# Shared tap products for neighbouring tiles of an audio tower, and the batch's inverse square root as a power on GpSimd

## The chip, the cores and the metric

One core of a Trainium2 chip runs the whole kernel. The metric is device time in microseconds: the median of the runs.

## The reference

64 recordings of 20,000 samples pass through seven 1-D convolutions (128 channels; kernel 10 stride 5, then four of kernel 3 stride 2, then two of kernel 2 stride 2). After each, a layer norm over the 128 channels and an exact GELU. Then come a final norm and a projection to 192 features, an attention without softmax over the 62 tokens of a recording, and two layers of routed experts. All of it is float32.

```python
CONVS = [(128, 10, 5)] + [(128, 3, 2)] * 4 + [(128, 2, 2)] * 2
...
for w, g, b, s in zip(conv_ws, ln_gs, ln_bs, strides):
    h = _conv1d(h, w, s)
    h = jnp.swapaxes(h, -2, -1)
    h = _fp32_layernorm(h, g, b)      # (x - mu) * rsqrt(var + 1e-5) * g + b, over 128 channels
    h = jnp.swapaxes(h, -2, -1)
    h = jax.nn.gelu(h, approximate=False)
...
h = h + _L0_attn_ref(_layernorm(h, axis=-1), ...)
h = h + _L0_ffn_ref(_layernorm(h, axis=-1), ...)
```

So output t of a layer with kernel 3 and stride 2 is w0 x[2t] + w1 x[2t+1] + w2 x[2t+2], each w a 128 x 128 matrix.

## The kernel before

A pass of the main loop takes two recordings, and 32 passes follow one another as a software pipeline; the routed experts run after the last. Positions are split by residue, so that a tile of a layer is 128 channels by 500 columns (2 x 250), and a pass computes 18 tiles of layers 1 to 7 in the order of `SLOTS`, with layer 0, its own norm and the attention in between. TensorE makes a tile tap by tap in PSUM (two banks in turn); the weights are centred, so that the mean is zero already. ScalarE squares the tile and copies it to SBUF; TensorE sums the squares over the channels; after six tiles VectorE works out the inverse square root of 128 x 125 variances with Newton steps and splits it into three bf16 parts. Eight slots after a tile was made, TensorE spreads its factor over the channels, VectorE multiplies, and ScalarE applies the GELU. The order of the work is one list that every engine walks through in its own queue, so that an engine that waits at one entry does not go on to the next. After the last pass an ending of six steps finishes what the pipeline still holds.

Of the kernel before, what the change touches and what calls it, by code (L numbers as in the profile page):

```python
# [7 lines left out]
ALU = mybir.AluOpType  # L8
ACT = mybir.ActivationFunctionType
F32 = mybir.dt.float32  # L10
I32 = mybir.dt.int32
# [44 lines left out]
SLOTS = [(1, 0), (1, 1), (1, 2), (2, 2), (1, 3), (1, 4), (2, 3), (1, 5), (4, 0), (1, 6), (1, 7), (7, 0),  # L56
         (2, 0), (3, 0), (2, 1), (6, 0), (3, 1), (5, 0)]
NS = len(SLOTS)
AT = {x: k for k, x in enumerate(SLOTS)}
SPREAD = {4: N, 5: 2 * T5, 6: 2 * T6, 7: 2 * T6}  # L60
# [6 lines left out]
DEPTH = 5  # L67
YCOPIES = 9
ATT = 9
GROUPS = 4  # L70

EXTRA = {0: "z", 1: "s", 2: "b", 3: "a0", 4: "l0 e0 e1", 5: "e2 e3 a1", 6: "a2", 7: "", 8: "l1 e4 e5", 9: "e6 e7 a3",
         10: "a4", 11: "l2 e8 e9", 12: "e10 e11 a5", 13: "a6", 14: "", 15: "l3 e12 e13", 16: "e14 e15 a7", 17: "a8"}
KINDS = {"z": "zmm", "s": "psum", "b": "pbc", "l": "l0", "e": "l0_gelu", "a": "att"}


LAST = [[(2, 2), (2, 3), (7, 0), (6, 0), (4, 0)], [(3, 0), (3, 1), (7, 0), (5, 0)], [(4, 0), (6, 0)],
        [(5, 0), (7, 0)], [(6, 0)], [(7, 0)]]  # L80
NLAST = sum(len(x) for x in LAST)
# [8 lines left out]
def order(first, last, with_next):  # L90

    out = []
    for s in range(NS):
        out.append(("taps", s))
        if s >= LAG or not first:
            out.append(("bcast", s - LAG))
        if s >= 1 or not first:
            out.append(("colsum", s - 1))
            if s % BATCH == 0:
                out.append(("newton", s // BATCH - 1))  # L100
        out.append(("conv", s))
        for word in EXTRA[s].split():
            what, n = KINDS[word[0]], int(word[1:] or 0)
            if what == "att" or with_next:
                out.append((what, n))
    return out


def finish_order():

    out = [("taps", NS), ("bcast", NS - LAG), ("colsum", NS - 1), ("newton", NB - 1), ("conv", NS),
           ("taps", NS + 1), ("bcast", NS - LAG + 1), ("colsum", NS), ("conv", NS + 1), ("colsum", NS + 1)]
    passes = [[] for _ in LAST]
    for step, slots in ((0, 1), (1, 2), (2, 3), (4, 4)):
        passes[step] = [(slots, k) for k in range(ATT)]
    at = NS
    for step, slots in enumerate(LAST):
        end = at + len(slots)
        todo = list(passes[step])
        if step == 0:  # L120
            out += [("bcast", k) for k in range(NS - LAG + 2, NS)]
        for k in range(at + 2 if step == 0 else at, end):
            out += [("taps", k), ("conv", k)]
            out += [("att", todo.pop(0))] if todo else []
            out.append(("colsum", k))
        out.append(("newton", NB + step))
        out += [("att", todo.pop(0)) for _ in range(min(len(todo), 3))]
        for k in range(at, end):
            out.append(("bcast", k))
            out += [("att", todo.pop(0))] if todo else []  # L130
        out += [("att", x) for x in todo]
        at = end
    return out + [("att", (5, k)) for k in range(ATT)]


def batch_of(k):

    if k < NS:
        return k // BATCH, k % BATCH, BATCH
    at = NS  # L140
    for step, slots in enumerate(LAST):
        if k < at + len(slots):
            return NB + step, k - at, len(slots)
        at += len(slots)


def slot_of(k):
    return SLOTS[k % NS] if k < NS else [x for step in LAST for x in step][k - NS]


def made(layer, t, k):

    if k < NS:
        return AT[layer, t] if AT[layer, t] <= k - (LAG + 1) else AT[layer, t] - NS
    return max(x for x in range(k) if slot_of(x) == (layer, t))


def audio_tower(nc, xt, w0, wc, aff, projw, projb, wqkv, bq, bkv, wproj, bproj, wr, br, w1, b1, w2, b2,
                ident, center, ones, onesc, gmask, rmask, mmask, amask, valid, bmask, tri, iota, ids, select, partm,
                xs_dram, yc_dram, yu_dram, out):  # L160
    with ExitStack() as ctx:
# [6 lines left out]
        def sem(name):  # L168
# [4 lines left out]
        ps_l = psum("ps_l", [P, 3, 512])  # L173
# [4 lines left out]
        l0_banks = [ps_a, ps_l[:, 0, :], ps_l[:, 1, :], ps_l[:, 2, :]]  # L178

        up_banks = [ps_l[:, 0:2, :], ps_y]  # L180
        out_banks = [ps_r, ps_l[:, 2, :]]
# [27 lines left out]
        views = {"wcv": (P, NTAP, C), "center_sb": (P, P), "w0c": (P, HALF, PITCH), "w0t": (XR, P),  # L209
                 "w0r": (XR, 2, P), "projw_sb": (P, C2), "projb_sb": (P, C2), "wqkv_sb": (P, 2, 3 * C2),  # L210
                 "bkv_sb": (P, 2 * C2), "wproj_sb": (P, 2, C2), "bproj_sb": (P, C2), "xnorm": (XR, 2, N),
                 "vv": (P, BLK), "y0": (P, BLK), "na": (P, BLK), "nb": (P, BLK), "c2": (P, BLK), "d2": (P, BLK),
# [5 lines left out]
        EXTRA_WORK = 4 * 2 * XR - 2 * N  # L218
        n_work = (8 + YCOPIES) * N + EXTRA_WORK
# [19 lines left out]
        wproj_sb, bproj_sb, xnorm, nt = view("wproj_sb"), view("bproj_sb"), view("xnorm"), view("nt")  # L239
# [10 lines left out]
        prod = work[0:XR, (6 + YCOPIES) * N:(8 + YCOPIES) * N].rearrange("p (a n) -> p a n", a=2)  # L250
        prx = work[:, (6 + YCOPIES) * N:n_work]
# [20 lines left out]
        h2 = sb("h2", [P, NT, C2])  # L272
        x2 = sb("x2", [P, NT, C2])
        lg = sb("lg", [P, NT, 2 * NE])
        x2_flat = x2[:].rearrange("p j n -> p (j n)")
        h2_flat = h2[:].rearrange("p j n -> p (j n)")
        lg_flat = lg[:].rearrange("p j n -> p (j n)")
# [10 lines left out]
        ycopy_done = sem("ycopy_done")  # L288
        colsum_ready = sem("colsum_ready")
# [77 lines left out]
        half = COMMON // 2  # L367
        BITS = 27
        STEPS = 11
# [4 lines left out]
        yu = w1_all[:, 0:PAIRS * C2].rearrange("p (j n) -> p j n", j=PAIRS)  # L374

        @block.sync
        def _(sp):
# [84 lines left out]
            for q in range(4):  # L462
                sp.wait_ge(mixed_u, (q + 1) * 8)
                for b in range(2):
                    sp.dma_start(out[8 * q:8 * q + 8, b, :, :].rearrange("j t n -> t j n"),
                                 h2[PAD6 * b:PAD6 * b + T6, DEPTH + 8 * q:DEPTH + 8 + 8 * q, :]).then_inc(stored, 16)
            sp.wait_ge(stored, 16 * 8)
# [4 lines left out]
        def _(pool_e):  # L472
# [15 lines left out]
            def body(i):  # L488
                for k in (0, 6):
                    token_rstd(i, k)  # L490

            with pool_e.Fori(0, PAIRS + DEPTH) as i:
                body(i)
# [4 lines left out]
            for u in range(2):  # L498
                pool_e.wait_ge(placed, u + 1)
                for j in range(PAIRS):  # L500
                    nc.gpsimd.indirect_dma_start(xs_dram, offset(ap=dest[:, u, j:j + 1], axis=0), x2[:, DEPTH + j, :],
                                                 None).then_inc(scattered[u], 16)
# [4 lines left out]
            for j in range(PAIRS):  # L507
                nc.gpsimd.indirect_dma_start(x2[:, DEPTH + j, :], None, yc_dram,
                                             offset(ap=src[:, 0, j:j + 1], axis=0)).then_inc(gathered_c, 16)
# [10 lines left out]
        def _(act):  # L520
# [44 lines left out]
            def body(i, first=False, last=False, with_next=True):  # L565
                for what, k in order(first, last, with_next):
                    if what == "conv":
# [5 lines left out]
                    elif what == "att":  # L573
                        attention(i, k)
# [9 lines left out]
            body(PAIRS - 1, last=True, with_next=False)  # L584
            for what, k in finish_order():
                if what == "conv":
# [22 lines left out]
        def _(dve):  # L609
# [14 lines left out]
            for _ in range(2):  # L624
                nc.vector.memset(spare(), 0.0).then_inc(ycopy_done, 1)
# [4 lines left out]
            nc.vector.tensor_tensor(wcv[:], wcv[:], wmean[:].unsqueeze(2).to_broadcast([P, NTAP, C]),  # L630
                                    ALU.subtract).then_inc(w_center, 1)
# [9 lines left out]
            LINK0 = links[0]  # L641
            ATT_LINKS = 7

            def rsqrt(i):


                n = [0]
# [6 lines left out]
                then(nc.vector.tensor_scalar(v, ps_l[0:BLK, 2, 0:4 * 2 * HALF], EPS, EPS, ALU.add, ALU.max))  # L654
                then(nc.vector.tensor_scalar(y.bitcast(I32), v.bitcast(I32), -0.5, float(0x5F3759DF), ALU.mult, ALU.add))
                then(nc.vector.tensor_tensor(a, y, y, ALU.mult))
                then(nc.vector.tensor_tensor(c, a, v, ALU.mult))
                then(nc.vector.tensor_scalar(d, c, 0.375, -1.25, ALU.mult, ALU.add))
# [723 lines left out]
```

## Time and profile before

| | |
|---|---|
| time, median of 2 runs | 3062.66 us (3062.16 to 3063.16) |
| the profiled execution's own time | 3063.12 us |
| its span | 3061.3 us |
| TensorE busy | 2741.0 us (90%) |
| weight loads busy (beside the matmuls) | 1536.7 us (50%) |
| VectorE busy | 1312.3 us (43%) |
| ScalarE busy | 1453.0 us (47%) |
| GpSimd busy | 181.0 us (6%) |
| mean granted TensorE clock | 0.946 |

The span is that of the core's first to last instruction. A busy time is the time in which at least one instruction of that engine was under way. A clock of 1.00 is the higher of TensorE's two levels. The rows of a stretch give the engine's busy microseconds in it and the number of instructions (x...).

### The profile page before, as it was taken

The page shows a single profiled execution, that of the slowest core. Times are in us where ns is not written, and L with a number is a line of the kernel's source. Part 1 is how long each engine was busy: PE and PEld are TensorE (multiplying, and loading weights), DVE is VectorE, ACT ScalarE, POOL GpSimd, SP SyncE. Part 2 cuts the span into 40 slices and gives each one's busy share as a digit, 9 for nine tenths or more (in the row PEclk, how much of TensorE's full clock was granted, in tenths as well). Part 3 has the DMA queues.
Part 4 walks back from the last instruction along what each step waited for, and adds up shares of the span by engine and source line. Part 5 has one row for each costly group of instructions (what it writes and reads, how often), then busy time and mean ns, then how long its engine had stood idle before and what let it go on. Part 6 is the DMA issues. An engine that isn't in the chain of part 4 may idle for free.

```text
span 3061.3 us, 51156 instructions
## 1 busy us (share of the span) xinstructions
PE 2741.0 (90%) x16516; PEld 1536.7 (50%) x16517; DVE 1312.3 (43%) x3802; ACT 1453.0 (47%) x2667; POOL 181.0 (6%) x216
## 2 busy tenths in 40 slices
PE   4999999999999999999999999999999863599970
PEld 2444444444444444444444444444444432589970
DVE  2444444444444444444444444444444444463341
ACT  1455555555555555555555555555555320123320
POOL 1000000000000000000000000000000000303412
PEclk8999999999999999999999999999999865699995
DMA  4000000000000000000000000000000003212212
GB/s 124 5 5 6 6 5 4 4 4 4 4 4 4 4 4 4 4 4 4 4 4 4 4 4 4 4 5 6 6 0 1 1 0 110 81 37 79 81 45 67
DMA packets 59427, 57.63 MB, mean 19 GB/s; under 512 B 12504, under 2 KB 55352, under 8 KB 59264
## 3 DMA queue, kind: packets, MB, share of 16 engines
q1 hardware_dynamic: 53248, 44.59, 5.3%
q0 software_dynamic: 6144, 12.59, 1.4%
q8 instruction: 20, 0.33, 0.0%
q14 instruction: 15, 0.12, 0.0%
HBM read 35.61 MB, written 21.53 MB: 19 GB/s over the span
## 4 chain that ended last, share of the span: by engine, by line
issue 83%; PE 10%; POOL 2%; DVE 1%; SPq 1%; DMA 1%; POOLq 0%; DVEq 0%; ACT 0%
PE ps_r L1271 2%; PE ps_l L1271 2%; PE ps_l L1261 1%; PE ps_l L1262 1%; PE ps_y L1261 1%; PE ps_y L1262 1%; POOL pool L514 1%; POOL trs L486 1%; SPq L424 0%; DMA pool<-in_w 0%; PE ps_a L1235 0%; SPq L425 0%; PE ps_v L1251 0%; POOL pool L475 0%; PE ps_v L1252 0%
## 5 line engine op out<-in xcount | busy, mean ns | idle before, releaser
L1123 PE MATMUL ps_y<-pool 128*128 128x500 f32 (+2 forms) x3264 | 1557.7, 587 | 13.5 <-ACT pool L561 10.6
L561 ACT ACTIVATE pool<-pool,aff_sb 128x500 f32<-128x500 f32 (+2 forms) x555 | 428.3, 772 | 890.2 <-DVE pool L759 890.1
L1123 PEld LDWEIGHTS ps_y<-pool 128*128 128x128 f32 x3264 | 542.1, 191 | 522.4 <-issue 461.7
L759 DVE TENSOR_TENSOR pool<-pool,ps_r 128x500 f32<-128x500 f32 (+1 forms) x591 | 360.5, 610 | 836.5 <-PE ps_r L1148 832.8
L549 ACT ACTIVATE pool<-ps_y 128x500 f32<-128x500 f32 (+1 forms) x591 | 308.8, 523 | 73.2 <-PE ps_y L1123 73.2
L1148 PEld LDWEIGHTS ps_r<-parts,select_sb 128*128 128x128 bf16 x2364 | 169.7, 97 | 288.5 <-issue 271.4
L551 ACT ACTIVATE pool<-ps_y 128x500 f32<-128x500 f32 (+1 forms) x591 | 313.5, 530 | 0.0
L542 ACT ACTIVATE pool<-ps_l,aff_sb 128x500 f32<-128x500 f32 x384 | 281.1, 772 | 0.0
L1137 PE MATMUL ps_v<-pool,mean_sb 128*32 128x125 f32 (+2 forms) x4728 | 234.8, 270 | 23.7 <-ACT pool L549 23.7
L1148 PE MATMUL ps_r<-parts,select_sb 128*128 128x125 bf16 (+2 forms) x2364 | 215.4, 213 | 13.8 <-DVE parts L748 8.3
L486 POOL TENSOR_TENSOR trs<-tv,mhalf 128x1 f32<-128x1 f32 x74 | 40.7, 550 | 2514.9 <-DVE tv L686 2514.9
L1086 PE MATMUL ps_a<-pool 32*128 32x500 f32 x256 | 143.6, 641 | 9.9 <-ACT pool L542 8.6
L1086 PE MATMUL ps_l<-pool 32*128 32x500 f32 x768 | 145.4, 641 | 0.0
L1137 PEld LDWEIGHTS ps_v<-pool,mean_sb 128*32 128x32 f32 x4728 | 93.4, 108 | 88.7 <-ACT pool L549 33.1
L542 ACT ACTIVATE pool<-ps_a,aff_sb 128x500 f32<-128x500 f32 x128 | 98.4, 768 | 50.9 <-PE ps_l L1086 50.9
L601 ACT ACTIVATE pool<-ps_l 128x512 f32<-128x512 f32 (+1 forms) x62 | 30.4, 491 | 152.3 <-PE ps_l L1262 150.1
L601 ACT ACTIVATE pool<-ps_y 128x512 f32<-128x512 f32 (+1 forms) x62 | 30.5, 491 | 132.9 <-PE ps_y L1262 132.9
L1261 PE MATMUL ps_y<-pool 128*128 128x128 f32 x372 | 75.1, 284 | 6.6 <-DVE pool L969 6.6
L1072 PEld LDWEIGHTS ps_l<-id_sb,pool 125*128 125x128 f32 x512 | 61.2, 196 | 35.2 <-DVE pool L664 35.2
L1072 PE MATMUL ps_l<-id_sb,pool 125*128 125x125 f32 x512 | 67.3, 286 | 10.1 <-DVE pool L664 10.1
L1261 PE MATMUL ps_l<-pool 128*128 128x128 f32 x372 | 74.1, 281 | 1.4 <-DVE pool L969 1.4
L1262 PE MATMUL ps_y<-pool 65*128 65x128 f32 x372 | 74.3, 282 | 0.0
(224 smaller groups left out, 2843.0 us busy)
## 6 DMA issues: line engine op xcount, KB each, us to landing
pool<-in_xt SPq DMA_DIRECT2D x480, 19.5 KB
xs_dram<-zrow SPq DMA_DIRECT2D x31, 192.0 KB, 2.8
pool<-xs_dram SPq DMA_DIRECT2D x62, 96.0 KB
pool<-in_w SPq DMA_DIRECT2D x8, 576.0 KB
yc_dram<-pool SPq DMA_DIRECT2D x34, 96.0 KB
pool<-in_w SPq DMA_DIRECT2D x8, 384.0 KB
out_dram<-h SPq DMA_DIRECT2D x8, 372.0 KB
yu_dram<-pool SPq DMA_DIRECT2D x28, 96.0 KB
```

The costliest lines, as they stand in the source:

```text
L542: nc.scalar.activation(act0[:, r, :, 0:Q], act_in, ACT.Gelu, bias=aff_sb[:, 1, 0:1], scale=aff_sb[:, 0, 0:1]).then_inc(l0_gelu, 1)
L549: nc.scalar.activation(sq[:, k % 2, 0:n], ps_y[:, k % 2, 0:n], ACT.Square).then_inc(sq_done, 1)
L551: nc.scalar.activation(ycp[:, k % YCOPIES, 0:n], ps_y[:, k % 2, 0:n], ACT.Identity).then_inc(ycopy_done, 1)
L561: nc.scalar.activation(dst, src, ACT.Identity if layer == 7 else ACT.Gelu, bias=aff_sb[:, 1, layer:layer + 1], scale=aff_sb[:, 0, layer:la ...
L759: nc.vector.tensor_tensor(nrm[:, k % 2, 0:n], ycp[:, k % YCOPIES, 0:n], ps_r[:, 0:n], ALU.mult).then_inc(norm_done, 1)
L1072: last = mm(ps_l[0:XR, h, j * BLK:(j + 1) * BLK], prx[0:BLK, m * XR:(m + 1) * XR], id_sb[0:BLK, 0:BLK], start=True, stop=True)
L1086: last = mm(l0_banks[q][:, 0:N], w0r[rows, j % 2, :], xnorm[rows, h, :], start=True, stop=True)
L1123: last = mm(ps_y[:, k % 2, 0:n].rearrange("p (b q) -> p b q", b=2), wcv[:, TAP0[layer] + tap, :], rows[tap], start=(tap == 0), stop=(tap = ...
L1137: last = mm(ps_v[QUAD * j:QUAD * (j + 1), 0:w], mean_sb[:, hot:hot + QUAD], sq[:, k % 2, j * w:(j + 1) * w], start=(row == 0), stop=(row = ...
L1148: last = mm(ps_r[:, j * w:(j + 1) * w], select_sb[:, j * BATCH + row, :], parts[:, batch % NB, 0:w], start=True, stop=True)
L1261: mm(at_f, w1_cur[k][:, 0, f * P:(f + 1) * P], xt_ch[k][:, 0, :], start=True, stop=False)
L1262: last = mm(at_f, w1_cur[k][0:CB + 1, 1, f * P:(f + 1) * P], xt_ch[k][0:CB + 1, 1, :], start=False, stop=True)
```

## The change

Layers 1 to 3 are worked in units of two neighbouring tiles. With S = (w0 + w2) x[2t+2], made once into its own bank, the two outputs are w1 x[2t+1] + w0 (x[2t] - x[2t+2]) + S and w1 x[2t+3] + w2 (x[2t+4] - x[2t+2]) + S. VectorE makes the two differences ahead (`differences`); ScalarE copies S to SBUF (`share`); VectorE adds it to each bank while it takes the tile to SBUF (`add_shared`); ScalarE squares the tile from SBUF. Layers 4 to 7 stay single tiles, now in the bank of S. The list of work is divided into smaller entries (`odd`, `mid`, `even`, `second`, `square`), with the preparation of layer 0, the statistics and the token norms cut into pieces that stand at named places in a unit (`EXTRA`). VectorE's Newton steps for a batch's inverse square root go; GpSimd raises the 128 x 125 variances to the power -0.5 in one instruction (`slot_rstd`). The pipeline is four passes deep instead of five (`DEPTH`), the ending is ordered anew (`LAST`, `finish_order`), the results of a pass lie in a ring (`place`), and the final store is cut into 16 pieces instead of eight. Semaphore counts and buffers follow. The core of the diff:

```diff
+UNITS = [(1, 0), (2, 0), (2, 2), (4, 0), (6, 0), (1, 2), (1, 4), (1, 6), (3, 0), (5, 0), (7, 0)]
+TURN = {1: 0, 2: 1, 3: 1, 4: 2, 5: 2, 6: 3, 7: 3}
+LAST = [[(2, 0), (2, 2), (4, 0), (6, 0)], [(3, 0), (5, 0), (7, 0)], [(4, 0), (6, 0)], [(5, 0), (7, 0)],
+        [(6, 0)], [(7, 0)]]
+PAIRED = 3
+def slots_of(unit):
+    layer, t = unit
+    return [(layer, t), (layer, t + 1)] if layer <= PAIRED else [unit]
...
-DEPTH = 5
+DEPTH = 4
...
+EXTRA = {0: {"first": "z", "early": "c-2 c-1 n-0 n-1", "mid": "a4"},
+         1: {"early": "n-2", "even": "c0 c1", "half": "y", "late": "s"},
+         2: {"early": "q0", "even": "c2 c3", "mid": "q1 a5", "last": "q2"},
+         3: {"first": "a6", "mid": "c4 c5 n00", "last": "n01 b"},
+         4: {"mid": "x6 n02"},
+         5: {"early": "c6 a7", "half": "w", "even": "c7"},
+         6: {"half": "a8", "even": "c8 c9", "mid": "a0"},
+         7: {"early": "x0", "half": "c10 c11 n10", "mid": "n11"},
+         8: {"half": "n12", "even": "c12 c13", "mid": "a1"},
+         9: {"mid": "c14 a2 c15"},
+         10: {"mid": "a3"}}
...
-def order(first, last, with_next):
+def order(first, with_next):
     out = []
-    for s in range(NS):
-        out.append(("taps", s))
-        if s >= LAG or not first:
-            out.append(("bcast", s - LAG))
-        if s >= 1 or not first:
-            out.append(("colsum", s - 1))
-            if s % BATCH == 0:
-                out.append(("newton", s // BATCH - 1))
-        out.append(("conv", s))
-        for word in EXTRA[s].split():
-            what, n = KINDS[word[0]], int(word[1:] or 0)
-            if what == "att" or with_next:
-                out.append((what, n))
+    def extra(u, where):
+        for word in EXTRA[u].get(where, "").split():
+            what, arg = KINDS[word[0]], word[1:]
+            before = arg[0:1] == "-" or what in ("att", "ln") and int(arg) >= LATE_ATT
+            if before and first or what in PREP and not with_next:
+                continue
+            if what == "newton":
+                out.append((what, (-1 if before else int(arg[0]), int(arg[1]))))
+            else:
+                out.append((what, int(arg or 0)))
+    def bcast(k):
+        if k >= 0 or not first:
+            out.append(("bcast", k))
+    evictions = []
+    for u, unit in enumerate(UNITS):
+        k = UNIT_AT.index(u)
+        extra(u, "first")
+        if unit[0] <= PAIRED:
+            out.append(("odd", k))
+            extra(u, "early")
+            out.append(("mid", k))
+            extra(u, "half")
+            out += evictions + [("even", k)]
+            extra(u, "even")
+            bcast(k - LAG)
+            extra(u, "mid")
+            out.append(("second", k))
+            extra(u, "late")
+            evictions = []
+            if u in L0_AFTER and with_next:
+                out.append(("l0", L0_AFTER[u]))
+                evictions = [("l0_gelu", n) for n in range(GROUPS * L0_AFTER[u], GROUPS * (L0_AFTER[u] + 1))]
+            out += evictions[:2] + [("square", k + 1)]
+            evictions = evictions[2:]
+            bcast(k + 1 - LAG)
+        else:
+            bcast(k - LAG)
+            extra(u, "mid")
+            out += evictions + [("single", k)]
+            evictions = []
+        extra(u, "last")
     return out
...
+        def tile(layer, r):
+            src = {1: act0, 2: act1, 3: act2}[layer]
+            R = {1: 16, 2: 8, 3: 4}[layer]
+            return src[:, r % R, :, r // R:r // R + Q]
+        def wide(a):
+            return a.rearrange("p (b q) -> p b q", b=2)
...
+            def slot_rstd(i, batch):
+                Bn = i * NB + batch
+                pool_e.wait_ge(stat_seq, Bn * STEPS + 1)
+                nc.gpsimd.tensor_tensor(rstd, vv, mhalf[:, 0:1].to_broadcast([P, BLK]), ALU.pow).then_inc(rstd_ready, 1)
+            def body(i, first=False):
+                if not first:
+                    slot_rstd(i, -1)
+                    token_rstd(i - 1, 6)
+                slot_rstd(i, 0)
+                token_rstd(i, 0)
+                slot_rstd(i, 1)
...
+            def share(i, k):
+                act.wait_ge(shared_ready, i * (NP // 2) + added_before(k) // 2 + 1)
+                if not (isinstance(i, int) and i * NP + added_before(k) == 0):
+                    act.wait_ge(added, i * NP + added_before(k))
+                nc.scalar.activation(shared, ps_c[:, 0:N], ACT.Identity).then_inc(c_done, 1)
             def squares(i, k):
                 T = i * NS + k
-                n = SPREAD.get(slot_of(k)[0], N)
-                act.wait_ge(y_ready, T + 1)
-                nc.scalar.activation(sq[:, k % 2, 0:n], ps_y[:, k % 2, 0:n], ACT.Square).then_inc(sq_done, 1)
-                act.wait_ge(norm_done, T + 1)
-                nc.scalar.activation(ycp[:, k % YCOPIES, 0:n], ps_y[:, k % 2, 0:n], ACT.Identity).then_inc(ycopy_done, 1)
+                layer, _ = slot_of(k)
+                n = SPREAD.get(layer, N)
+                if layer > PAIRED:
+                    act.wait_ge(y_ready, T + 1)
+                    act.wait_ge(norm_done, T + 1)
+                    nc.scalar.activation(ycp[:, k % YCOPIES, 0:n], ps_c[:, 0:n], ACT.Identity).then_inc(c_done, 1)
+                    act.wait_ge(c_done, i * NU + unit_at(k) + 1)
+                else:
+                    act.wait_ge(added, i * NP + added_before(k) + 1)
+                if not (isinstance(T, int) and T < 2):
+                    act.wait_ge(summed, T - 1)
+                nc.scalar.activation(sq[:, k % 2, 0:n], ycp[:, k % YCOPIES, 0:n], ACT.Square).then_inc(sq_done, 1)
...
+            by_tap = wcv[:, 0:3 * PAIRED, :].rearrange("p (l t) c -> p l t c", t=3)
+            nc.vector.tensor_tensor(wmid, by_tap[:, :, 0, :], by_tap[:, :, 2, :], ALU.add).then_inc(w_center, 1)
...
-            def statistics(i, batch):
+            def statistics(i, batch, piece):
                 Bn = i * NB + batch
-                n = [0]
+                n = [4 * piece]
                 def then(ins):
                     n[0] += 1
                     ins.then_inc(stat_seq, 1)
                     dve.wait_ge(stat_seq, Bn * STEPS + n[0])
                 b = batch % NB
-                dve.wait_ge(colsum_ready, Bn + 1)
-                then(ts(vv, ps_v[:, 0:BLK], EPS, None, ALU.add))
-                then(ts(y0.bitcast(I32), vv.bitcast(I32), -0.5, float(0x5F3759DF), ALU.mult, ALU.add))
-                then(tt(na, y0, y0, ALU.mult))
-                then(tt(nb, na, vv, ALU.mult))
-                then(stt(na, nb, -10.0 / 3.0, nb, ALU.add, ALU.mult))
-                then(stt(d2, na, 5.0, y0, ALU.add, ALU.mult))
-                then(stt(na, d2, -0.5 * 0.375 ** 3, d2, ALU.mult, ALU.mult))
-                then(tt(c2, na, vv, ALU.mult))
-                stt(high[:], c2, 1.5 * 0.375, d2, ALU.add, ALU.mult)
-                then(stt(rstd, c2, 1.5 * 0.375, d2, ALU.add, ALU.mult))
-                stt(second[:], high[:], partm_sb[:, 0:1], rstd, ALU.mult, ALU.add)
-                then(stt(rest, high[:], partm_sb[:, 0:1], rstd, ALU.mult, ALU.add))
-                last = stt(parts[:, b, :], second[:], partm_sb[:, 1:2], rest, ALU.mult, ALU.add)
-                n[0] += 1
-                assert n[0] == STEPS
-                last.then_inc(stat_seq, 1)
+                if piece == 0:
+                    dve.wait_ge(summed, i * NS + batch_end(batch))
+                    ts(vv, ps_v[:, 0:BLK], EPS, None, ALU.add).then_inc(stat_seq, 1)
+                elif piece == 2:
+                    n[0] = 1
+                    dve.wait_ge(rstd_ready, Bn + 1)
+                    then(nc.vector.tensor_copy(high[:], rstd))
+                    stt(second[:], high[:], partm_sb[:, 0:1], rstd, ALU.mult, ALU.add)
+                    then(stt(rest, high[:], partm_sb[:, 0:1], rstd, ALU.mult, ALU.add))
+                    last = stt(parts[:, b, :], second[:], partm_sb[:, 1:2], rest, ALU.mult, ALU.add)
+                    n[0] += 1
+                    assert n[0] == STEPS
+                    last.then_inc(stat_seq, 1)
+            def differences(i, k):
+                layer, t = slot_of(k)
+                at_d = diff_place(k)
+                pairs_at = [x for x in range(-NS, k) if PAIR_TILES[x % NS if x < NS else x] % 2 == 0
+                            and slot_of(x)[0] <= PAIRED and diff_place(x % NS if x < 0 else x) == at_d]
+                if not isinstance(i, int) or i * NS + pairs_at[-1] >= 0:
+                    dve.wait_ge(y_ready, i * NS + pairs_at[-1] + 2)
+                counts = [source(layer, 2 * t + d, k) for d in (0, 2, 4)]
+                if layer == 1:
+                    dve.wait_ge(l0_gelu, i * RES0 + max(counts))
+                elif not isinstance(i, int) or i * NS + max(counts) > 2:
+                    dve.wait_ge(gelu_done, i * NS + max(counts))
+                for a in range(2):
+                    nc.vector.tensor_tensor(wide(diff[:, at_d, a, :]), tile(layer, 2 * t + 4 * a), tile(layer, 2 * t + 2),
+                                            ALU.subtract).then_inc(diff_ready, 1)
+            def add_shared(i, k, first):
+                dve.wait_ge(y_ready, i * NS + k + 1)
+                dve.wait_ge(c_done, i * NU + unit_at(k) + 1)
+                dve.wait_ge(norm_done, i * NS + k + 1)
+                nc.vector.tensor_tensor(ycp[:, k % YCOPIES, :], ps_y[:, 0 if first else 1, 0:N], shared,
+                                        ALU.add).then_inc(added, 1)
...
+            def product(bank, w, rows, start, stop):
+                return mm(wide(bank), w, rows, start=start, stop=stop)
+            def odd(i, k):
                 layer, t = slot_of(k)
-                if layer == 1:
-                    last = max((2 * t + d - 1) % RES0 for d in range(3))
-                    pe.wait_ge(l0_gelu, i * RES0 + last + 1)
-                    return
-                sources = {2: [(2 * t + d) % 8 for d in range(3)], 3: [(2 * t + d) % 4 for d in range(3)], 4: [0, 1]}
-                last = max(made(layer - 1, x, k) for x in sources.get(layer, [0]))
+                need(i, layer, 2 * t + 1, k)
+                if not isinstance(i, int) or i * NP + added_before(k) > 0:
+                    pe.wait_ge(added, i * NP + added_before(k) - 1)
+                product(ps_y[:, 0, 0:N], wcv[:, TAP0[layer] + 1, :], tile(layer, 2 * t + 1), True, False)
+            def middle(i, k, evicted):
+                layer, t = slot_of(k)
+                need(i, layer, 2 * t + 2, k)
+                c_free(i, k, evicted)
+                product(ps_c[:, 0:N], wmid[:, layer - 1, :], tile(layer, 2 * t + 2), True, True).then_inc(shared_ready, 1)
+            def c_free(i, k, evicted):
+                if not isinstance(i, int) or i * NU + unit_at(k) > 0:
+                    pe.wait_ge(c_done, i * NU + unit_at(k))
+                pe.wait_ge(l0_gelu, evicted)
+            def even(i, k):
+                layer, t = slot_of(k)
+                pe.wait_ge(diff_ready, i * NP + added_before(k) + 1)
+                product(ps_y[:, 0, 0:N], wcv[:, TAP0[layer], :], wide(diff[:, diff_place(k), 0, :]),
+                        False, True).then_inc(y_ready, 1)
+            def second(i, k):
+                layer, t = slot_of(k)
+                need(i, layer, 2 * t + 3, k)
+                if not isinstance(i, int) or i * NP + added_before(k) > 0:
+                    pe.wait_ge(added, i * NP + added_before(k))
+                product(ps_y[:, 1, 0:N], wcv[:, TAP0[layer] + 1, :], tile(layer, 2 * t + 3), True, False)
+                pe.wait_ge(diff_ready, i * NP + added_before(k) + 2)
+                product(ps_y[:, 1, 0:N], wcv[:, TAP0[layer] + 2, :], wide(diff[:, diff_place(k), 1, :]),
+                        False, True).then_inc(y_ready, 1)
```

In the new list the letters in `EXTRA` stand for: z and s the two products of layer 0's statistics, y and q their VectorE pieces, b its broadcast, w the normalised samples, c a tile's column sum, n a batch's statistics (batch, piece), a attention step, x token norm.

## Rows read from the trace of the kernel before

**Rows 1.** Stretches: one pass; each engine's busy us (instructions), clock, DMA share, GB/s.
```profile
1010.97:1084.38 73.41, 71.69 (x431) 35.93 (x427) 32.45 (x90) 41.23 (x78) 1.10 (x2) 1.00 0.02 4
```

**Rows 2.** Timeline in one pass: start us, duration us, engine, line, operation, count.
```profile
1053.56 2.78 PE L1123 MATMUL ps_y<-pool 128*128 128x500 f32 x6
...
1056.85 1.11 PE L1123 MATMUL ps_y<-pool 128*128 128x500 f32 x2
```

**Rows 3.** Groups by line, 500 to 2000 us: busy us, mean ns | idle before, releaser.
```profile
L759 DVE TENSOR_TENSOR pool<-pool,ps_r 128x500 f32<-128x500 f32 x306 | 205.7, 672 | 461.6 <-PE ps_r L1148 461.6
...
L551 ACT ACTIVATE pool<-ps_y 128x500 f32<-128x500 f32 x306 | 176.6, 577 | 0.0
...
L486 POOL TENSOR_TENSOR trs<-tv,mhalf 128x1 f32<-128x1 f32 x41 | 22.6, 550 | 1477.9 <-DVE tv L686 1477.9
...
L740 DVE SCALAR_TENSOR_TENSOR pool<-pool 128x125 f32<-128x125 f32 x61 | 17.7, 291 | 2.1
```

More of the change, by code:

```diff
@@ L65 @@
 NB = NS // BATCH
-DEPTH = 5
+DEPTH = 4
 YCOPIES = 9
 ATT = 9
+LATE_ATT = 4
 GROUPS = 4
[L74 to L81, printed above, removed]
+L0_AFTER = {5: 0, 6: 1, 7: 2, 8: 3}
+PREP = ("zmm", "prod", "psum", "rsqrt", "pbc", "xnorm")
+EXTRA = {0: {"first": "z", "early": "c-2 c-1 n-0 n-1", "mid": "a4"},
[10 rows of a table added]
+KINDS = {"z": "zmm", "y": "prod", "s": "psum", "q": "rsqrt", "b": "pbc", "w": "xnorm", "a": "att", "x": "ln",
+         "n": "newton", "c": "colsum"}
 def tile_of(n):
@@ L109, in finish_order, with unit_steps @@
+def unit_steps(k):
+    if slot_of(k)[0] > PAIRED:
+        return [("single", k)]
+    return [("odd", k), ("mid", k), ("even", k), ("second", k), ("square", k + 1)]
 def finish_order():
[L111 to L115, printed above, removed]
@@ L133, in finish_order, with att, all_of @@
-    return out + [("att", (5, k)) for k in range(ATT)]
+    out = []
+    def att(n, k):
+        out.append(("att", (n, k)))
+        if k in (0, 6):
+            out.append(("ln", (n, k)))
+    def all_of(batch):
+        return [("newton", (batch, x)) for x in range(3)]
+    a = NS
+    out += [("bcast", a - 8), ("bcast", a - 7), ("colsum", a - 2), ("colsum", a - 1)] + all_of(NB - 1)
+    att(0, 4)
+    out += unit_steps(a) + [("bcast", a - 6), ("bcast", a - 5), ("colsum", a), ("colsum", a + 1)]
@@ new lines, in finish_order @@
+    att(0, 5)
+    out += [("bcast", a - 4), ("bcast", a - 3)]
+    att(0, 6)
+    out += unit_steps(a + 2) + [("bcast", a - 2), ("bcast", a - 1), ("colsum", a + 2), ("colsum", a + 3)]
+    att(0, 7)
+    out += unit_steps(a + 4) + unit_steps(a + 5) + [("colsum", a + 4), ("colsum", a + 5)] + all_of(NB)
+    todo = [(0, 8)] + [(1, k) for k in range(ATT)]
+    passes = 1
+    for step, units in enumerate(LAST):
+        slots = [x for unit in units for x in slots_of(unit)]
+        if step:
+            k = a
+            for unit in units:
+                out += unit_steps(k)
+                if todo:
+                    att(*todo.pop(0))
+                out += [("colsum", x) for x in range(k, k + len(slots_of(unit)))]
+                k += len(slots_of(unit))
+            out += all_of(NB + step)
+        for _ in range(min(len(todo), 2)):
+            att(*todo.pop(0))
+        for k in range(a, a + len(slots)):
+            out.append(("bcast", k))
+            if slot_of(k)[0] == 7:
+                passes += 1
+                todo += [(passes, x) for x in range(ATT)]
+            elif todo:
+                att(*todo.pop(0))
+        a += len(slots)
@@ L136, in batch_of @@
+    for x in todo:
+        att(*x)
+    return out
 def batch_of(k):
@@ L140, in batch_of, with batch_end, added_before, unit_at @@
     at = NS
[L141 to L144, printed above, removed]
+    for step, units in enumerate(LAST):
+        n = sum(len(slots_of(unit)) for unit in units)
+        if k < at + n:
+            return NB + step, k - at, n
+        at += n
+def batch_end(batch):
+    if batch < NB:
+        return (batch + 1) * BATCH
+    return NS + sum(len(slots_of(unit)) for step in LAST[:batch - NB + 1] for unit in step)
 def slot_of(k):
-    return SLOTS[k % NS] if k < NS else [x for step in LAST for x in step][k - NS]
+    return SLOTS[k % NS] if k < NS else ENDING[k - NS]
 def made(layer, t, k):
     if k < NS:
-        return AT[layer, t] if AT[layer, t] <= k - (LAG + 1) else AT[layer, t] - NS
+        return AT[layer, t] - NS * (TURN[layer + 1] - TURN[layer])
     return max(x for x in range(k) if slot_of(x) == (layer, t))
+def added_before(k):
+    return PAIR_TILES[k] if k >= 0 else PAIR_TILES[k + NS] - NP
+def unit_at(k):
+    return UNIT_AT[k] if k >= 0 else UNIT_AT[k + NS] - NU
 def audio_tower(nc, xt, w0, wc, aff, projw, projb, wqkv, bq, bkv, wproj, bproj, wr, br, w1, b1, w2, b2,
@@ L287, in audio_tower @@
         sq_done = sem("sq_done")
-        ycopy_done = sem("ycopy_done")
-        colsum_ready = sem("colsum_ready")
+        shared_ready = sem("shared_ready")
+        c_done = sem("c_done")
+        added = sem("added")
+        diff_ready = sem("diff_ready")
+        summed = sem("summed")
         stat_seq = sem("stat_seq")
@@ L486, in token_rstd @@
                 nc.gpsimd.tensor_tensor(trs[:], tv[:], mhalf[:, 0:1], ALU.pow).then_inc(trstd_ready, 1)
[L488 to L493, printed above, removed]
+            def slot_rstd(i, batch):
[9 more added lines that the diff above has]
+                slot_rstd(i, 1)
+            body(0, first=True)
+            with pool_e.Fori(0, PAIRS - 1) as j:
+                body(j + 1)
+            for what, k in finish_order():
+                if what == "newton" and k[1] == 0:
+                    slot_rstd(PAIRS - 1, k[0])
+                elif what == "att" and k[1] in (0, 6):
+                    token_rstd(PAIRS - 1 + k[0], k[1])
             pool_e.wait_ge(cleared, 16 * TILES // 2)
@@ L563, in finish, with body @@
                                      scale=aff_sb[:, 0, layer:layer + 1]).then_inc(gelu_done, 1)
-            def body(i, first=False, last=False, with_next=True):
-                for what, k in order(first, last, with_next):
-                    if what == "conv":
+            def body(i, first=False, with_next=True):
+                for what, k in order(first, with_next):
+                    if what == "mid":
+                        share(i, k)
+                    elif what in ("even", "single", "square"):
                         squares(i, k)
@@ L583, in _ @@
                 body(j + 1)
-            body(PAIRS - 1, last=True, with_next=False)
+            body(PAIRS - 1, with_next=False)
             for what, k in finish_order():
-                if what == "conv":
+                if what == "mid":
+                    share(PAIRS - 1, k)
+                elif what in ("even", "single", "square"):
                     squares(PAIRS - 1, k)
@@ L756, in normalise, with body @@
                 dve.wait_ge(bcast_ready, T + 1)
                 dve.wait_ge(gelu_done, T + 1)
-                dve.wait_ge(ycopy_done, T + 3)
+                if layer > PAIRED:
+                    dve.wait_ge(c_done, i * NU + unit_at(k) + 1)
+                else:
+                    dve.wait_ge(added, i * NP + added_before(k) + 1)
                 nc.vector.tensor_tensor(nrm[:, k % 2, 0:n], ycp[:, k % YCOPIES, 0:n], ps_r[:, 0:n],
                                         ALU.mult).then_inc(norm_done, 1)
-            def body(i, first=False, last=False, with_next=True):
-                for what, k in order(first, last, with_next):
+            def body(i, first=False, with_next=True):
+                for what, k in order(first, with_next):
@@ L764, in body @@
                     if what == "newton":
-                        statistics(i, k)
+                        statistics(i, *k)
+                    elif what == "odd":
+                        differences(i, k)
+                    elif what in ("even", "second"):
+                        add_shared(i, k + (what == "second"), what == "even")
                     elif what == "bcast":
@@ L768, in body @@
                     elif what == "att":
-                        attention(i, k)
-                    elif what in ("zmm", "psum", "pbc"):
-                        prep(i + 1, what)
+                        attention(i - 1 if k >= LATE_ATT else i, k)
+                    elif what == "ln":
+                        layernorm(i - 1 if k >= LATE_ATT else i, k)
+                    elif what == "prod":
+                        products(i + 1)
+                    elif what == "rsqrt":
+                        rsqrt(i + 1, k)
+                    elif what == "xnorm":
+                        samples(i + 1)
             dve.wait_ge(load_x, 16 * XLOADS)
-            for what in ("zmm", "psum", "pbc"):
-                prep(0, what)
+            products(0)
+            for piece in range(3):
+                rsqrt(0, piece)
+            samples(0)
             body(0, first=True)
@@ new lines, in single @@
+            def single(i, k, evicted):
+                layer, _ = slot_of(k)
+                n = SPREAD[layer]
+                if layer == 4:
+                    rows = [(t, act3[:, t % 2, :, t // 2:t // 2 + Q]) for t in (0, 2, 1)]
+                elif layer == 5:
+                    rows = [(t, act4[:, :, t:t + 2 * T5 - 1:2]) for t in range(2)]
+                elif layer == 6:
+                    rows = [(t, act5[:, :, t:t + 2 * T6 - 1:2]) for t in range(2)]
+                else:
+                    rows = [(0, act6.rearrange("p (b q) -> p b q", b=2))]
+                last = max(made(layer - 1, x, k) for x in ((0, 1) if layer == 4 else (0,)))
+                c_free(i, k, evicted)
@@ L1114, in conv @@
-            def conv(i, k, last_tap):
-                layer, t = slot_of(k)
-                n = SPREAD.get(layer, N)
-                rows = taps(layer, t)
-                if not last_tap:
-                    need(i, k)
-                    pe.wait_ge(ycopy_done, i * NS + k + 1)
-                for tap in range(len(rows) - 1, len(rows)) if last_tap else range(len(rows) - 1):
-                    last = mm(ps_y[:, k % 2, 0:n].rearrange("p (b q) -> p b q", b=2), wcv[:, TAP0[layer] + tap, :],
-                              rows[tap], start=(tap == 0), stop=(tap == len(rows) - 1))
-                if last_tap:
-                    last.then_inc(y_ready, 1)
+                for x, (t, a) in enumerate(rows):
+                    ins = product(ps_c[:, 0:n], wcv[:, TAP0[layer] + t, :], a, x == 0, x == len(rows) - 1)
@@ L1187, in attention, with body @@
                 last.then_inc(att_ps, 1)
-            def body(i, first=False, last=False, with_next=True):
-                attended, evicted = i * ATT, i * RES0 + (RES0 - GROUPS + 1)
-                for what, k in order(first, last, with_next):
-                    if what in ("taps", "conv"):
-                        conv(i, k, what == "conv")
+            def body(i, first=False, with_next=True):
+                c_evicted = i * RES0 + (RES0 if first else RES0 - GROUPS + 1)
+                a_evicted = i * RES0 + RES0
+                u, att_read = 0, None
+                for what, k in order(first, with_next):
+                    if what == "odd":
+                        odd(i, k)
+                    elif what == "mid":
+                        middle(i, k, c_evicted)
+                        u = UNIT_AT[k]
+                    elif what == "even":
+                        even(i, k)
+                    elif what == "second":
+                        second(i, k)
+                    elif what == "single":
+                        single(i, k, c_evicted)
                     elif what == "colsum":
```

275 lines of the change are left out of this document (147 added, 128 removed).

## The prediction

> TensorE bounds the kernel where the change acts. One pass over a pair of recordings takes 73.41 us, and TensorE is busy for 71.69 of them at a granted clock of 1.00; VectorE works 32.45 us and ScalarE 41.23 [rows 1].
>
> What is removed: seven units of two neighbouring tiles per pass need five tap products instead of six. A tap is two matmul records; six records take 2.78 us and two take 1.11, so one tap is 0.835 us at the margin [rows 2]. Seven fewer are 5.8 us per pass, 187 us over 32 passes, and three more units in the ending make 190.
>
> What is added lies beside TensorE. VectorE gets 14 differences and 14 additions per pass, at about the 0.67 us of its present product of the same shape 18.8 us, and loses eight Newton steps of 0.29 us in each of three batches, 7.0 us [rows 3]: about 44 us of a pass of 67.6. ScalarE swaps fourteen 0.577 us copies for seven [rows 3], so falls to about 37. Neither becomes the bound, but there are more hands to pass through: shared product, copy, addition, square, column sum. The power over 125 columns has no price here; one column takes 0.55 us on GpSimd [rows 3]. I estimate 3 to 6 us, which the order mostly hides: about 4 us in the tightest batch, more in the others. I add 1 us of new waiting per pass, 32 us, and nothing for the ending, where longer and shorter chains roughly cancel.
>
> Sum: 3063 - 190 + 32 = 2905 us.
>
> The strongest way to a slower end is that the wide power costs 10 us or more on GpSimd: VectorE then stands in its in-order queue at three batches per pass, some 13 us per pass beyond the slack, and the time is about 3290 us.
>
> I predict 2905 us, range 2845 to 2990; chances: faster by over 2% 0.83, within 2% 0.08, slower by over 2% 0.09.

## The result, and the profile after

The changed kernel takes 4520.89 us (4517.22 to 4524.55, 2 runs) against 3062.66 us. The ratio is 1.476, with an interval of 1.472 to 1.479. It is 1458 us slower.

The page after: the span, the busy time of each engine with its share and instructions, and the granted TensorE clock in 40 slices.

```profile
span 4522.8 us, 53929 instructions
...
PE 2669.2 (59%) x16042; PEld 1492.3 (33%) x16043; DVE 1631.2 (36%) x3873; ACT 1411.0 (31%) x2437; POOL 2245.8 (50%) x316
...
PEclk8788877777777888877777777888877776558996
...
L630 POOL TENSOR_TENSOR pool<-pool,mhalf 128x125 f32<-128x125 f32 x102 | 2066.1, 20256 | 760.1 <-DVE pool L910 760.1
```

TensorE's busy time fell only from 2741.0 to 2669.2 us, and its share of the span from 90% to 59%. GpSimd went from 181.0 to 2245.8 us, 2066.1 of them in the 102 powers over 128 x 125 (L630).

One pass after the change, as [rows 1] have one before it (stretch, its length, busy us and instructions of PE, PEld, DVE, ACT and POOL, clock, DMA share, GB/s):

```profile
1485.37:1601.42 116.05, 69.42 (x415) 34.62 (x414) 42.77 (x94) 39.84 (x70) 61.87 (x5) 0.79 0.01 3
```

A pass takes 116.05 us instead of 73.41. TensorE works 69.42 of them, VectorE 42.77, ScalarE 39.84 and GpSimd 61.87: no engine is full. So the pass is set by waiting along a chain and not by any engine's work.

Groups by line of the kernel after, from 500 to 3500 us, which answer to [rows 3] (busy us, mean ns of one | idle before, and its releaser):

```profile
L630 POOL TENSOR_TENSOR pool<-pool,mhalf 128x125 f32<-128x125 f32 x79 | 1600.1, 20254 | 535.7 <-DVE pool L910 535.7
...
L957 DVE TENSOR_TENSOR pool<-pool,ps_r 128x500 f32<-128x500 f32 x389 | 261.2, 671 | 207.0 <-PE ps_r L1391 201.2
...
L944 DVE TENSOR_TENSOR pool<-ps_y,pool 128x500 f32<-128x500 f32 x363 | 245.7, 677 | 375.7 <-PE ps_y L1317 368.4 <-DVE pool L825 7.3
...
L936 DVE TENSOR_TENSOR pool<-pool 128x500 f32<-128x500 f32 x362 | 228.5, 672 | 1.4
...
L703 ACT ACTIVATE pool<-ps_c 128x500 f32<-128x500 f32 x181 | 105.0, 580 | 102.0 <-PE ps_c L1317 98.7
...
L625 POOL TENSOR_TENSOR trs<-tv,mhalf 128x1 f32<-128x1 f32 x52 | 28.7, 553 | 876.9 <-DVE tv L852 876.9
```

The power over 128 x 125 takes 20.25 us. The multiplication by the factor (L957, before L759) still takes 0.67 us, and the new additions (L944) and differences (L936) take 0.68 and 0.67 us. ScalarE's copies of the shared product (L703) take 0.58 us. Only GpSimd's line is far from what was expected.

Who waited for whom in the same stretch of 3000 us, some 26 passes (total us, times, longest):

```profile
DVE high L914 <- POOL pool L630: 1186.8, 78, 18.1
...
PE ps_r L1391 <- DVE parts L917: 728.8, 52, 14.7
...
PE ps_y L1317 <- DVE pool L936: 459.5, 26, 17.7
```

VectorE waits 1186.8 us for the power, 45.6 us per pass in three waits, and TensorE in turn waits 728.8 + 459.5 us, 45.7 us per pass, for what VectorE does next. The two numbers are the same wait, seen one engine further on: in each batch TensorE's wait ends on what VectorE does right after the power (L917 or L936).

The timeline of the tightest of the three batches (start us, duration us, instruction, and in brackets the idle time before it and its releaser):

```profile
1485.37 20.26 POOL L630 TENSOR_TENSOR pool<-pool,mhalf 128x125 f32<-128x125 f32 x1 [0.16 <-DVE pool L910]
...
1488.88 1.00 PE L1317 MATMUL ps_c<-pool 128*128 128x500 f32 x2
...
1505.66 0.23 DVE L914 CAST high<-pool 128x125 bf16<-128x125 f32 x1 [18.10 <-POOL pool L630]
...
1506.58 0.35 DVE L917 SCALAR_TENSOR_TENSOR parts<-second,partm_sb,pool 128x125 bf16<-128x125 bf16 x1
1506.84 1.26 DVE L936 TENSOR_TENSOR pool<-pool 128x500 f32<-128x500 f32 x2
...
1507.57 2.04 PE L1317 MATMUL ps_y<-pool 128*128 128x500 f32 x2 [17.68 <-DVE pool L936]
...
1514.57 1.06 PE L1317 MATMUL ps_y<-pool 128*128 128x500 f32 x2
```

Two matmul records are one tap. TensorE makes the tap products that it already can and starts its last one at 1488.88. VectorE stands at the first use of the power's result until 1505.66; the differences for the next unit are behind it in the same queue, and TensorE starts again at 1507.57, after 17.68 us. The two records of that tap take 2.04 us, and those of another tap seven microseconds later 1.06 us. The stretches around this wait show why (the columns of [rows 1]; the clock is the third number from the right):

```profile
1485.00:1495.00 10.00, 4.89 (x39) 3.13 (x37) 0.86 (x4) 3.61 (x8) 9.84 (x2) 0.86 0.00 0
1495.00:1505.00 10.00, 0.00 (x0) 0.00 (x0) 0.00 (x0) 0.00 (x0) 10.00 (x1) 0.50 0.00 0
1505.00:1515.00 10.00, 7.43 (x31) 3.02 (x32) 5.82 (x12) 1.95 (x3) 0.63 (x1) 0.61 0.08 20
1515.00:1525.00 10.00, 10.00 (x69) 4.72 (x68) 7.48 (x18) 8.26 (x15) 0.55 (x1) 1.00 0.05 12
```

While TensorE is idle its granted clock falls to 0.50, the lower of its two levels, and after the wait it is back at 1.00 only in the stretch from 1515 us on.

The two other powers of this pass take 20.26 and 20.24 us, and VectorE's waits for them, in brackets, are shorter, because it has more work left between their start and its first use of their result:

```profile
1545.38 0.23 DVE L914 CAST high<-pool 128x125 bf16<-128x125 f32 x1 [14.47 <-POOL pool L630]
...
1582.16 0.23 DVE L914 CAST high<-pool 128x125 bf16<-128x125 f32 x1 [13.08 <-POOL pool L630]
```

So the order of the work hides 2.2, 5.8 and 7.2 us of the three powers of a pass.

### The profile page after: what moved, and what is told of

Its sections match the earlier page's. It is cut to its first block, busy times and chain, and to the rows that moved or that the text cites. A ratio compares the mean times of both kernels' runs of the same rounds, so it can differ in the third digit from the quotient of the medians.

```text
span 4522.8 us, 53929 instructions
## 1 busy us (share of the span) xinstructions
PE 2669.2 (59%) x16042; PEld 1492.3 (33%) x16043; DVE 1631.2 (36%) x3873; ACT 1411.0 (31%) x2437; POOL 2245.8 (50%) x316
## 4 chain that ended last, share of the span: by engine, by line
issue 52%; POOL 33%; PE 10%; DVE 2%; SPq 1%; DMA 0%; ACT 0%; POOLq 0%; DVEq 0%
POOL pool L630 32%; PE ps_r L1536 1%; PE ps_c L1536 1%; PE ps_y L1526 1%; PE ps_w L1526 1%; PE ps_y L1527 1%; PE ps_w L1527 1%; POOL trs L625 1%; PE ps_y L1317 1%; POOL pool L668 1%; PE ps_c L1317 0%; SPq L530 0%; SPq L563 0%; ACT pool L696 0%; DMA pool<-in_w 0%
## 5 line engine op out<-in xcount | busy, mean ns | idle before, releaser
L630 POOL TENSOR_TENSOR pool<-pool,mhalf 128x125 f32<-128x125 f32 x102 | 2066.1, 20256 | 760.1 <-DVE pool L910 760.1
L1317 PE MATMUL ps_y<-pool 128*128 128x500 f32 x1816 | 1082.4, 706 | 580.7 <-DVE pool L936 580.7
L718 ACT ACTIVATE pool<-pool 128x500 f32<-128x500 f32 (+2 forms) x592 | 337.4, 570 | 1878.5 <-DVE pool L944 1871.7
L1317 PEld LDWEIGHTS ps_y<-pool 128*128 128x128 f32 x1816 | 359.8, 226 | 870.1 <-DVE pool L936 674.6
L957 DVE TENSOR_TENSOR pool<-pool,ps_r 128x500 f32<-128x500 f32 (+2 forms) x592 | 361.5, 611 | 341.5 <-PE ps_r L1391 331.0
L944 DVE TENSOR_TENSOR pool<-ps_y,pool 128x500 f32<-128x500 f32 x454 | 307.4, 677 | 481.0 <-PE ps_y L1317 472.9
L1317 PE MATMUL ps_c<-pool 128*128 128x500 f32 (+2 forms) x1004 | 411.8, 514 | 3.9 <-ACT pool L712 1.3
L936 DVE TENSOR_TENSOR pool<-pool 128x500 f32<-128x500 f32 x454 | 286.5, 672 | 20.4 <-ACT pool L696 18.8
L1317 PEld LDWEIGHTS ps_c<-pool 128*128 128x128 f32 x1004 | 170.2, 192 | 153.4 <-issue 102.9
L696 ACT ACTIVATE pool<-ps_w,aff_sb 128x500 f32<-128x500 f32 x256 | 182.4, 769 | 0.0
L703 ACT ACTIVATE pool<-ps_c 128x500 f32<-128x500 f32 x227 | 131.6, 580 | 144.1 <-PE ps_c L1317 140.3
```

The lines of the kernel that those rows point to most:

```text
L630: nc.gpsimd.tensor_tensor(rstd, vv, mhalf[:, 0:1].to_broadcast([P, BLK]), ALU.pow).then_inc(rstd_ready, 1)
L696: nc.scalar.activation(act0[:, r, :, 0:Q], act_in, ACT.Gelu, bias=aff_sb[:, 1, 0:1], scale=aff_sb[:, 0, 0:1]).then_inc(l0_gelu, 1)
L703: nc.scalar.activation(shared, ps_c[:, 0:N], ACT.Identity).then_inc(c_done, 1)
L718: nc.scalar.activation(sq[:, k % 2, 0:n], ycp[:, k % YCOPIES, 0:n], ACT.Square).then_inc(sq_done, 1)
L936: nc.vector.tensor_tensor(wide(diff[:, at_d, a, :]), tile(layer, 2 * t + 4 * a), tile(layer, 2 * t + 2), ALU.subtract).then_inc(diff_ready, 1)
L944: nc.vector.tensor_tensor(ycp[:, k % YCOPIES, :], ps_y[:, 0 if first else 1, 0:N], shared, ALU.add).then_inc(added, 1)
```

## Experiments

### Newton steps back on VectorE, in the new order with shared products

```diff
-        STEPS = 4
+        STEPS = 11
...
-                nc.gpsimd.tensor_tensor(rstd, vv, mhalf[:, 0:1].to_broadcast([P, BLK]), ALU.pow).then_inc(rstd_ready, 1)
...
-                elif piece == 2:
-                    n[0] = 1
-                    dve.wait_ge(rstd_ready, Bn + 1)
-                    then(nc.vector.tensor_copy(high[:], rstd))
+                    then(ts(vv, ps_v[:, 0:BLK], EPS, None, ALU.add))
+                    then(ts(y0.bitcast(I32), vv.bitcast(I32), -0.5, float(0x5F3759DF), ALU.mult, ALU.add))
+                    then(tt(na, y0, y0, ALU.mult))
+                    then(tt(nb, na, vv, ALU.mult))
+                elif piece == 1:
+                    then(stt(na, nb, -10.0 / 3.0, nb, ALU.add, ALU.mult))
...
```

> The changed kernel with the Newton steps back on VectorE, in three pieces at the places where the new list names them; GpSimd has only the 128x1 powers. Theory (the whole loss is the 20.26 us power, which VectorE waits out in its queue for 15.2 us in the mean, 1186.8 us over 78 batches): a pass falls from 116.05 to between 67.6 and 71 us, and the time to 2850 to 2990 us, faster than before. Rival (the longer hand-off of the paired tiles, shared product, copy, addition, square, column sum, or VectorE's 42.8 us of work per pass makes TensorE wait): the passes stay well over the 73.4 us of before and the time lies above 3200 us.

Measured: 2812.19 us (2810.3 to 2822.84, 4 runs) against 3063.01 for the kernel before (7 runs); the ratio is 0.919, with an interval of 0.917 to 0.921. This step, put back, takes 1709 us off the changed kernel, and what is left of the change is 251 us faster than before. Two late passes of it and then 28 passes together, in the columns of [rows 1]:

```profile
1401.35:1468.70 67.35, 65.20 (x413) 32.89 (x413) 48.74 (x118) 40.06 (x69) 1.09 (x2) 0.97 0.03 5
1468.70:1534.46 65.76, 63.59 (x413) 31.92 (x413) 48.73 (x118) 39.84 (x69) 1.09 (x2) 1.00 0.03 5
```

```profile
217.34:2066.88 1849.54, 1788.83 (x11538) 898.44 (x11537) 1364.57 (x3304) 1116.59 (x1932) 30.64 (x56) 1.00 0.02 5
```

The two take 67.35 us, at a mean clock of 0.97, and 65.76 us at 1.00; the 28 passes take 66.06 us in the mean. The mean pass and the time of the kernel both lie below the theory's ranges. VectorE is busy for 48.7 us of a pass, more than in the changed kernel, and still hardly holds TensorE up. TensorE's waits between 500 and 2000 us, some 22 passes:

```profile
PE ps_r L1388 <- DVE parts L914: 19.5, 46, 0.4
PE ps_r L1388 <- DVE pool L954: 16.1, 46, 0.5
PE ps_y L1314 <- DVE pool L933: 6.4, 22, 0.3
```

That is 42 us in all, 1.9 us per pass, where the changed kernel has over 45. The rival falls: neither the longer hand-off of the paired tiles nor VectorE's load is what the changed kernel waits for. The page of this run has as many matmuls as the changed kernel's, 16042:

```profile
PE 2484.1 (88%) x16042; PEld 1407.7 (50%) x16043; DVE 1837.0 (65%) x4689; ACT 1411.8 (50%) x2437; POOL 179.9 (6%) x214
```

They are busy for 2484.1 us here, at a mean granted clock of 0.939, and for 2669.2 us in the changed kernel, at 0.782: the lower clock makes the same matmuls 185 us longer. The rest of the 1709 us is idle time of TensorE.

### The power alone, in the kernel before

```diff
-                then(ts(vv, ps_v[:, 0:BLK], EPS, None, ALU.add))
-                then(ts(y0.bitcast(I32), vv.bitcast(I32), -0.5, float(0x5F3759DF), ALU.mult, ALU.add))
...
-                stt(high[:], c2, 1.5 * 0.375, d2, ALU.add, ALU.mult)
-                then(stt(rstd, c2, 1.5 * 0.375, d2, ALU.add, ALU.mult))
+                ts(vv, ps_v[:, 0:BLK], EPS, None, ALU.add).then_inc(stat_seq, 1)
+                n[0] = 1
+                dve.wait_ge(rstd_ready, Bn + 1)
+                then(nc.vector.tensor_copy(high[:], rstd))
...
+                nc.gpsimd.tensor_tensor(rstd, vv, mhalf[:, 0:1].to_broadcast([P, BLK]), ALU.pow).then_inc(rstd_ready, 1)
```

> The kernel before with only the batch's inverse square root moved to one 128x125 power on GpSimd; tiles, taps and order are those of before. Theory: three powers of 20.26 us per pass, each met in VectorE's queue with about 5 to 7 us of other work to hide it, cost 40 to 45 us per pass and a lower clock after each wait: 4350 to 4650 us. Rival (the power hurts only with the paired tiles and the new list, whose entries stand closer together): under 3400 us.

Measured: 5074.88 us in one run, 2012 us above the kernel before. The sign and the kind of the loss are the theory's, but it is larger than its range. One pass of it, 133.12 us, and the waits between 500 and 2000 us:

```profile
1423.96:1557.08 133.12, 81.07 (x427) 40.20 (x426) 25.75 (x66) 41.60 (x77) 61.86 (x6) 0.77 0.01 2
```

```profile
DVE high L754 <- POOL pool L491: 692.3, 34, 20.4
...
PE ps_y L1132 <- ACT pool L576: 196.6, 22, 17.6
PE ps_l L1073 <- DVE pool L687: 194.4, 11, 17.7
PE ps_r L1157 <- DVE pool L768: 183.5, 12, 15.3
```

VectorE's 34 waits come to 20.36 us each, the whole length of the power: in the old list nothing stands between the variances and the steps that need the power's result, so VectorE hides nothing of it. The 5 to 7 us of cover that the theory expected in VectorE's queue are not there. TensorE waits in turn, up to 17.6, 17.7 and 15.3 us: for a GELU (L576), whose input VectorE has yet to multiply, for VectorE's product for the statistics of the next pass's layer 0 (L687), and for a multiplication by the factor (L768). So the power is as harmful without the shared products. The rival falls: with the new list, which puts work between the two pieces, the power costs 1709 us and not 2012.

### A shorter power: 25 and 62 of the 125 columns

```diff
-                nc.gpsimd.tensor_tensor(rstd, vv, mhalf[:, 0:1].to_broadcast([P, BLK]), ALU.pow).then_inc(rstd_ready, 1)
+                nc.gpsimd.tensor_tensor(rstd[:, 0:25], vv[:, 0:25], mhalf[:, 0:1].to_broadcast([P, 25]), ALU.pow).then_inc(rstd_ready, 1)
...
+            nc.vector.memset(rstd, 1.0)
```

The second run has 62 in place of 25.

> The changed kernel, but GpSimd raises only the first 25 of the 125 columns of variances; the other 100 keep the factor 1.0, so those positions are not normalised. Hand-offs, places in the list and VectorE's work are those of the changed kernel. Theory: at 0.159 us per column ((20.25 - 0.55) / 124) the power takes 4.4 us, less than the about 5 us that the list hides, and the time falls to 2840 to 2980 us. Rival (the hand-off to GpSimd and back, or its place in VectorE's queue, costs whatever the length is): above 3300 us.

> As the run with 25 columns, but with 62 columns raised; the other 63 keep the factor 1.0, so those positions are not normalised. Theory: the power takes 10.2 us, 10 us less than with 125 columns, so of the 15.2 us that VectorE waits per batch about 5 are left, 15 to 17 us per pass with the clock beside it: 3300 to 3550 us. Rival (a loss that does not grow with the length of the power): the same time as with 25 columns within 2%, or as the changed kernel.

Measured, in one run each: 2858.11 us with 25 columns and 3484.6 us with 62, both inside the theory's ranges. The power of each run, and VectorE's waits for it between 500 and 2000 us, first with 25 columns:

```profile
L630 POOL TENSOR_TENSOR pool<-pool,mhalf 128x25 f32<-128x25 f32 x67 | 289.2, 4316 | 450.9 <-DVE pool L911 450.9
```

```profile
DVE high L915 <- POOL pool L630: 47.6, 22, 2.2
```

Then with 62 columns, with one pass of it:

```profile
L630 POOL TENSOR_TENSOR pool<-pool,mhalf 128x62 f32<-128x62 f32 x53 | 541.5, 10217 | 349.4 <-DVE pool L911 349.4
```

```profile
DVE high L915 <- POOL pool L630: 272.3, 52, 8.1
```

```profile
1452.72:1538.05 85.33, 68.81 (x415) 34.27 (x414) 42.78 (x94) 39.86 (x70) 31.75 (x5) 0.90 0.02 4
```

| columns | one power, us | time of the kernel, us |
|---|---|---|
| 25 | 4.32 | 2858.11 |
| 62 | 10.22 | 3484.6 |
| 125 | 20.26 | 4520.89 |

From 25 to 125 columns the time grows by 1663 us, and 102 powers grow by 102 x 15.94 = 1626 us. That the two are so near each other is chance: a part of each power stays hidden, and TensorE's slower matmuls make up for it. The page with 25 columns has the same number of matmuls, busy for 175 us less than the changed kernel's 2669.2:

```profile
PE 2493.9 (87%) x16042; PEld 1412.5 (49%) x16043; DVE 1621.1 (57%) x3874; ACT 1403.6 (49%) x2437; POOL 620.4 (22%) x316
```

The rest of the growth is idle time of TensorE. With 25 columns the hand-off, the queues and the places in the list are those of the changed kernel and 1663 us are gone, so it is the length that costs. The expected cover of about 5 us was too high for one of the three batches: the wait that is left with 25 columns occurs once per pass (22 times) and is 2.2 us long.

## Why the prediction was wrong

The prediction was 2905 us and the measured time is 4520.89. The cause is the power on GpSimd: one 128 x 125 power takes 20.25 us, there are 102 of them, VectorE waits in its queue for what of each is not hidden, and TensorE waits for VectorE. In a pass of 116.05 us, where the kernel before took 73.41, VectorE waited 45.6 us for the three powers, and TensorE as long for VectorE. With the Newton steps put back on VectorE and everything else of the change kept, the kernel took 2812.19 us; with the power cut to 25 of its 125 columns it took 2858.11.

- **Seven tap products fewer per pass, 190 us over the kernel: right, and a little low.** With the Newton steps back, 28 passes took 66.06 us in the mean, 7.35 us less than before, where seven taps of 0.835 us make 5.85; the whole kernel took 251 us less. TensorE's busy time per pass went from 71.69 to 63.9 us. That kernel also has the new order, the pipeline of four passes and the new ending, and which of them gave the part beyond the taps was not isolated, nor were the about 16 us outside the 32 passes (251 - 32 x 7.35).
- **VectorE and ScalarE do not become the bound: right.** VectorE was busy for 42.8 us of a pass with the power and 48.7 us with the Newton steps; the prediction had 44 with the power. ScalarE was busy for 39.8, where 37 was forecast.
- **The price of the power, 3 to 6 us, and with it 1 us of new waiting per pass: wrong, and this is the step that failed.** The power took 20.25 us, and the new waiting was 45.6 us per pass. The only row that bore on the price was a power over one column at 0.55 us, which bounds a power over 125 columns between 0.55 and 69 us, if no further column costs more than the first, and says no more. The 3 to 6 us rested on no row. The three lengths that were run lie on a line: 4.32, 10.22 and 20.26 us for 25, 62 and 125 columns are 0.159 us per column and 0.33 us besides. So by that line more than half of the single column's time was fixed cost, which its row alone could not tell.
- **What the order hides, about 4 us in the tightest batch and more in the others: right in kind, too high in the tightest one.** In a pass of the changed kernel VectorE waits 18.1, 14.5 and 13.1 us for the three powers, so 2.2, 5.8 and 7.2 us of them are hidden. The same numbers give the other lengths: at 10.22 us (62 columns) three powers less these 15.2 us leave 15.5 us, and 15.7 per pass were measured; at 4.32 us (25 columns) only the first wait is left, 2.1 us, and 2.2 was measured.
- **The slower rival, 3290 us for a power of 10 us or more: the mechanism happened, with a power of twice that length and about four times the loss.** The rival priced about 13 us per pass, 417 us in all, on 2873 us, which is the time before less the taps; measured were 1648 us on it. With 62 columns, so with a power of 10.22 us, the kernel took 3484.6 us and a pass 85.33 us, 19.3 above the one with the Newton steps: VectorE's waits were close to the rival's price at 15.7 us, and TensorE's work took 4.9 us longer at a mean clock of 0.90. The rival's chance of 0.09 was too low for a cost that could have lain anywhere between 0.55 and 69 us, set against at most a few microseconds of cover.
- **The clock was left out.** The forecast took TensorE at 1.00. With the waits the mean granted clock was 0.782, where it had been 0.946 before, and 16042 matmuls were busy for 2669.2 us where the same number took 2484.1 us with the Newton steps back: 185 us, about a ninth of the 1709 us between the two.

The new order did not cause the loss. The power put alone into the kernel before took 5074.88 us, 2012 us more than that kernel: there nothing stands between the power's start and VectorE's first use of it, and VectorE waited 20.36 us each time.

## What to carry to other kernels

An operation that moves to a nearly idle engine is judged by its latency against the work that stands between its start and the first use in each engine's queue, not by the busy share of either engine: here GpSimd was busy for 53% of a pass, and 102 powers of 20.25 us each still made the kernel 1709 us longer than the same kernel with the Newton steps on VectorE. Before such a move, time the operation alone in its real shape; one row of another shape is no price. When two changes come together, price and run each of them alone: with the power taken out again, the rest of the change, the shared products and their new order, made the kernel 8% faster than before.

## What the runs showed of the hardware

Powers over 128 partitions and 25, 62 and 125 columns took 4.32, 10.22 and 20.26 us on GpSimd, 0.159 us more per column, while VectorE's multiply-and-add over 128 x 125 takes 0.291 us in all, so that one power takes as long as about 70 of them. The Trainium skill, GPSIMD Engine Reference, section 4.1 (Engine selection), puts elementwise additions, products and maxima of two inputs on GpSimd at about half VectorE's speed; a power is not in that list, and by this case's rows it does not belong there.

VectorE's differences were not slowed by a power under way. Two pairs of differences, each with both inputs in SBUF, outside a power and in the middle of one (start us, duration us, in the changed kernel):

```profile
1515.45 1.26 DVE L936 TENSOR_TENSOR pool<-pool 128x500 f32<-128x500 f32 x2
...
1525.08 20.26 POOL L630 TENSOR_TENSOR pool<-pool,mhalf 128x125 f32<-128x125 f32 x1 [3.75 <-DVE pool L910]
...
1529.65 1.26 DVE L936 TENSOR_TENSOR pool<-pool 128x500 f32<-128x500 f32 x2
```

Both pairs took 1.26 us. The second pair started 4.57 us after the start of a power that went on for 14.4 us after the pair had ended. In the whole run 126 of the 454 differences lay wholly inside a power; they took 672 ns in the mean, as did the 328 outside one. The Trainium skill, SBUF — State Buffer, section "SBUF: two separate sides", says that a GpSimd instruction that reads SBUF and a VectorE instruction with two SBUF inputs exclude each other for the whole instruction. This trace does not agree for the power: the differences started and ended inside it.
